# Padding moved into the score matmul; v, token normalisation and h's high part on ScalarE; projection bias by TensorE

### What does this kernel compute?

```python
def _adaln(x, c, Wss, bss):
    mu = jnp.mean(x, axis=-1, keepdims=True)
    var = jnp.mean((x - mu) ** 2, axis=-1, keepdims=True)
    h = (x - mu) * jax.lax.rsqrt(var + LN_EPS)
    ss = _linear(jax.nn.silu(c), Wss, bss)
    s, sh = jnp.split(ss, 2, axis=-1)
    return (1.0 + s)[:, None, :] * h + sh[:, None, :]

h = _adaln(x, t_vec, Wss1, bss1)
qkv = _linear(h, Wqkv, bqkv).reshape(B, L, 3, nh, hd)
...
scores = jnp.einsum('bhqd,bhkd->bhqk', q, k) / jnp.sqrt(jnp.asarray(hd, x.dtype))
scores = scores + attn_mask + attn_bias
scores = jnp.where(key_padding_mask[:, None, None, :], big_neg, scores)
w = jax.nn.softmax(scores, axis=-1)
attn_out = jnp.einsum('bhqk,bhkd->bhqd', w, v)
...
x = x + _linear(attn_out, Wproj, bproj)
h2 = _adaln(x, t_vec, Wss2, bss2)
m = _linear(jax.nn.gelu(_linear(h2, Wmlp1, bmlp1), approximate=False), Wmlp2, bmlp2)
return x + m
```

### Which lines change?

Padding: a 49th row of each half of `stack` holds ones on the q side and the padding score of each key on the k side, loaded for each batch from a small DRAM tensor; the bias tile is made once. On ScalarE: eviction and installation of v, the token normalisation of the attention stage (as scale and shift, the shift made on VectorE), and the high part of h. The projection's bias with b_v folded in is added by a matmul with ones; b_v is no longer added to v. The transposes of the attention output go to `attn_ps` and `job_x` in place of `job_x` and `job_y`.

```diff
-    ROWS = 3 * D
+    ROWS = 3 * D + 1
+    PAD_SCORE = -2.0 ** 127
...
+    pad_scores = nc.dram_tensor("pad_scores", (B, S), F32, kind="Internal").ap()
...
@@ sync
+            sp.wait_ge(pad_rows_ready, 2)
+            sp.dma_start(pad_scores, pad_rows[:, 1]).then_inc(pad_saved, 16)
+            for half in range(2):
+                row = 64 * half + 3 * D
+                for t in range(2):
+                    sp.dma_start(stack[row:row + 1, t, 0].bitcast(F32),
+                                 pad_rows[0:1, 0].unsqueeze(1).to_broadcast([1, HALF // 2, S])).then_inc(ones_placed, 16)
...
                     for half in range(2):
+                        row = 64 * half + 3 * D
+                        sp.dma_start(stack[row:row + 1, t, 1].bitcast(F32),
+                                     pad_scores[bass.ds(b, 1)].unsqueeze(1).to_broadcast([1, HALF // 2, S])
+                                     ).then_inc(stack_loaded[t], 16)
                         heads = slice(4 * half, 4 * half + 4)
@@ gpsimd
-            def add_b_proj(b):
...
+            pool.tensor_scalar(pad_rows[:, 1], pad_keys[:], PAD_SCORE, None, ALU.mult).then_inc(pad_rows_ready, 1)
...
-                    if u == 7 and not first and chunk is None:
-                        add_b_proj(b + 1)
@@ scalar
+            def normalize_x(i):
+
+                act.wait_ge(ln_shift, i + 1)
+                wait(act, x_transposed, i)
+                act.nop(nofuse=True)
+                xb = tokens[:, bass.ds(i, 1)].rearrange("p o t c -> p (o t) c")
+                for t in range(TT):
+                    act.activation(xhat[:, t], xb[:, t], ACT.Identity, scale=ln_rs[:, t:t + 1],
+                                   bias=ln_nm[:, t:t + 1]).then_inc(xhat_ready, 1)
...
+            def modulate_high(b):
+
+                act.wait_ge(x_transposed, b + 1)
+                wait(act, h_split, b)
+                wait(act, v_products, b)
+                act.nop(nofuse=True)
+                modulate_into(hT_hi, b, 0, h_rounded)
+
+            def evacuate_v(b):
+                act.wait_ge(v_products, b + 1)
+                wait(act, v_installed, b)
+                act.activation(v_next[:], job_x[:], ACT.Copy).then_inc(v_evacuated, 1)
+
+            def install_v(b):
+
+                act.wait_ge(v_evacuated, b + 1)
+                wait(act, attended, GROUPS * b)
+                act.activation(v_ones[:, :, :, 0:D], v_next[:].rearrange("p t (h d) -> p t h d", d=D),
+                               ACT.Copy).then_inc(v_installed, 1)
...
-                    if s == 3 and nxt2:
+                    if s == 2 and nxt2 and qk:
+                        normalize_x(b + 2)
+                    if s == 3 and cur and qk:
+                        install_v(b)
+                    if s == 3 and nxt:
+                        evacuate_v(b + 1)
+                    if s == 4 and nxt2:
+                        modulate_high(b + 2)
+                    if s == 5 and nxt2:
                         modulate(b + 2, b + 2, 0)
@@ vector
+            def shift_of(i):
+
+                dve.wait_ge(ln_rstd, i + 1)
+                wait(dve, xhat_ready, 2 * i)
+                dve.scalar_tensor_tensor(ln_nm[:], ln_mv[:, :, 0], -1.0, ln_rs[:], ALU.mult, ALU.mult).then_inc(ln_shift, 1)
...
-            def make_bias(b):
...
-            def evacuate_v(b):
...
-            def install_v(b):
...
-                ps = (job_x, job_y)[qt][:].rearrange("p a b -> p (a b)").rearrange("p (h e) -> p h e", e=32)
+                ps = (attn_ps, job_x)[qt][:].rearrange("p a b -> p (a b)").rearrange("p (h e) -> p h e", e=32)
...
                     if s == 2 and nxt2 and qk:
-                        ln_normalize(b + 2, b + 2)
+                        shift_of(b + 2)
...
-                    if s == 3 and cur and qk:
-                        install_v(b)
-                    if s == 3 and nxt:
-                        evacuate_v(b + 1)
...
-                    if s == 5 and nxt2:
-                        dve.wait_ge(v_products, b + 2)
-                        round_h(b + 2)
...
-                    if s == 7 and nxt:
-                        make_bias(b + 1)
@@ tensor
             def k_tiles(b):
-                pe.wait_ge(h_modulated, 2 * b + 2)
+                pe.wait_ge(h_split, b + 1)
...
                 if p % 4 == 0:
-                    pe.wait_ge(stack_loaded[p // 4], 16 * 6 * (b + 1))
+                    pe.wait_ge(stack_loaded[p // 4], 16 * 8 * (b + 1))
...
+                if g == 0:
+                    wait(pe, normalized, 2 * b)
...
+                    pe.matmul(job_y[:, t], ones_r[:], proj_bias[:], start=True, stop=False)
                     last = products(job_y[:, t], [(attnT_hi[:, c, rows], attnT_lo[:, c, rows], wproj_hi[:, c],
-                                                   wproj_lo[:, c]) for c in range(CT)])
+                                                   wproj_lo[:, c]) for c in range(CT)], begun=True)
```

More of the change, by code:

```diff
@@ L80, in build_block @@
         mod = sb("mod", [P, 8, B])
-        bias_cols = sb("bias_cols", [P, 20])
+        bias_cols = sb("bias_cols", [P, 22])
         b_qk_col, b_ss_col, b_1_col = bias_cols[:, 0:4], bias_cols[:, 4:12], bias_cols[:, 12:20]
-        b_v_row = sb("b_v_row", [P, H])
         b_proj_row = sb("b_proj_row", [P, H])
+        b_v_cols = sb("b_v_cols", [P, CT, P])
+        proj_bias = sb("proj_bias", [P, H], F32R)
+        ones_r = sb("ones_r", [P, P], F32R)
         b_2_row = sb("b_2_row", [P, H])
-        pad_keys = sb("pad_keys", [P, B, S], U8)
-        base_bias = sb("base_bias", [P, TT, S])
+        pad_keys = sb("pad_keys", [B, S], U8)
+        pad_rows = sb("pad_rows", [B, 2, S])
         bias = sb("bias", [P, TT, S])
+        mask_raw = sb("mask_raw", [P, TT, S])
         ln_st = sb("ln_st", [P, TT, 6])
@@ L93, in build_block @@
         ln_rs = sb("ln_rs", [P, TT])
+        ln_nm = sb("ln_nm", [P, TT])
         minus_half = sb("minus_half", [P, TT])
@@ L117, in build_block @@
         result = sb("result", [P, TT, H])
-        bias_rows = attn_t[0:20, 3, 0:P]
+        bias_rows = attn_t[0:22, 3, 0:P]
         cnd = attn_t[0:B, 0]
@@ L152, in build_block @@
         w_rounded, w_split = sem("w_rounded"), sem("w_split")
-        base_ready, bias_ready, bq_scaled = sem("base_ready"), sem("bias_ready"), sem("bq_scaled")
-        ln_stats, ln_moments, ln_var_eps, ln_rstd, xhat_ready = (sem(n) for n in (
-            "ln_stats", "ln_moments", "ln_var_eps", "ln_rstd", "xhat_ready"))
+        ld_pad, pad_rows_ready, pad_saved = sem("ld_pad"), sem("pad_rows_ready"), sem("pad_saved")
+        ones_placed = sem("ones_placed")
+        bias_ready, bq_scaled = sem("bias_ready"), sem("bq_scaled")
+        ln_stats, ln_moments, ln_var_eps, ln_rstd, ln_shift, xhat_ready = (sem(n) for n in (
+            "ln_stats", "ln_moments", "ln_var_eps", "ln_rstd", "ln_shift", "xhat_ready"))
+        b_v_ready, b_v_products, b_proj_ready = sem("b_v_ready"), sem("b_v_products"), sem("b_proj_ready")
         x_transposed, h_modulated, h_rounded, h_split = (sem(n) for n in (
@@ L168, in build_block @@
         n_transposed, n_rounded, n_split = sem("n_transposed"), sem("n_rounded"), sem("n_split")
-        proj_products, x_biased, x1_ready, x1_biased = (sem(n) for n in (
-            "proj_products", "x_biased", "x1_ready", "x1_biased"))
+        proj_products, x1_ready, x1_biased = (sem(n) for n in (
+            "proj_products", "x1_ready", "x1_biased"))
         up_products, gelu_ready, gelu_rounded, gelu_split = (sem(n) for n in (
@@ L194, in _ @@
             for t in range(TT):
-                sp.dma_start(base_bias[:, t], attn_bias[t * P:(t + 1) * P, :]).then_inc(ld_bias, 16)
-                sp.dma_start(bias[:, t], attn_mask[t * P:(t + 1) * P, :]).then_inc(ld_bias, 16)
+                sp.dma_start(bias[:, t], attn_bias[t * P:(t + 1) * P, :]).then_inc(ld_bias, 16)
+                sp.dma_start(mask_raw[:, t], attn_mask[t * P:(t + 1) * P, :]).then_inc(ld_bias, 16)
             sp.dma_start(wproj_raw, w_proj.rearrange("(t p) n -> p t n", p=P)).then_inc(ld_proj, 16)
@@ L242, in _ @@
                 save_parts(0, K_HI, j)
+            sp.wait_ge(pad_saved, 16)
             load_stack(0, first=True)
@@ L298, in _ @@
             rstd(0)
+            pool.memset(pad_rows[:, 0], 1.0).then_inc(pad_rows_ready, 1)
+            pool.wait_ge(ld_pad, 16)
+            pool.tensor_scalar(pad_rows[:, 1], pad_keys[:], PAD_SCORE, None, ALU.mult).then_inc(pad_rows_ready, 1)
+            rstd(1)
             split_weights(0, w1_raw[:, 0], w1_hi[:, 0], w1_lo[:, 0])
-            rstd(1)
             split_weights(1, w1_raw[:, 1], w1_hi[:, 1], w1_lo[:, 1])
@@ L345, in _ @@
             act.dma_start(cnd, cond).then_inc(ld_cond, 16)
+            act.dma_start(pad_keys[:], key_padding).then_inc(ld_pad, 16)
             for half in range(2):
@@ L348, in _ @@
                               b_qkv[0:2 * H].rearrange("(t m h d) -> h t m d", m=4, h=2, d=D)[half]).then_inc(ld_rows, 16)
```

(96 more changed lines are left out.)

35 lines of the change are left out of this document (9 added, 26 removed).

### What did one profiled run look like?

The page is one execution under the profiler, slowest core; times in us unless marked ns, Lnnn a source line. Parts: engine busy times, 40 slices in busy tenths (PEclk is TensorE's granted clock), DMA queues, the critical chain, the costliest instruction groups (busy, mean ns, idle before and its releaser), DMA issues.

```text
span 599.7 us, 19022 instructions
## 1 busy us (share of the span) xinstructions
PE 533.6 (89%) x6243; PEld 462.7 (77%) x6243; DVE 494.6 (82%) x1687; ACT 278.9 (47%) x570; POOL 345.2 (58%) x334
## 2 busy tenths in 40 slices
PE   3758898998998898898988988798999999999998
PEld 3746676776776776776766766577999999999998
DVE  6858999999999999999999999975566765776564
ACT  2305645555555556545555556464342243224230
POOL 1557888888779779779788788891121112112100
PEclk9957999999999999999999999899999999999999
DMA  8677487478577586685695684600000100100011
GB/s 297 194 154 112 114 119 151 113 106 145 118 114 149 108 129 134 110 141 124 107 152 117 112 140 110 87 20 1 19 18 17 35 17 17 35 17 17 17 35 37
DMA packets 39074, 56.35 MB, mean 94 GB/s; under 512 B 4968, under 2 KB 31752, under 8 KB 39048
## 3 DMA queue, kind: packets, MB, share of 16 engines
q1 hardware_dynamic: 38096, 54.55, 46.2%
q10 hardware_dynamic: 952, 1.47, 0.7%
HBM read 35.02 MB, written 20.97 MB: 93 GB/s over the span
## 4 chain that ended last, share of the span: by engine, by line
PE 38%; DVE 35%; issue 17%; DMA 5%; SPq 3%; DVEq 2%; ACT 0%
DVE shifted L616 20%; PE attn_ps L791 5%; PE attn_ps L790 5%; PE attn_ps L792 5%; DVE qk L589 3%; DVE row_max L616 3%; PE scores_ps L790 3%; PE scores_ps L791 3%; PE scores_ps L792 3%; PE trans_ps L790 3%; PE trans_ps L792 2%; PE trans_ps L791 2%; DMA bias<-in_mask_SxS_ff_dram 2%; DMA stack<-qk_parts 2%; DVE v_ones L608 2%
## 5 line engine op out<-in xcount | busy, mean ns | idle before, releaser
L290 POOL TENSOR_TENSOR shifted<-shifted,row_max 128x512 f32<-128x512 f32 x256 | 272.1, 1088 | 67.9 <-DVE row_max L616 67.0
L386 ACT ACTIVATE probs_t<-trans_ps 128x512 f32<-128x512 f32 x256 | 139.0, 595 | 136.3 <-PE trans_ps L856 134.6
L616 DVE CUSTOM_DVE_ANT_0 shifted<-scores_ps,bias 128x256 f32<-128x256 f32 x512 | 185.5, 417 | 13.9 <-PE scores_ps L840 10.4
L840 PE MATMUL scores_ps<-stack 48*128 48x256 f32 x512 | 66.9, 337 | 30.2 <-DVE row_max L616 21.8
L856 PE MATMUL trans_ps<-ident,shifted 64*128 64x64 f32 x2048 | 88.6, 226 | 0.9 <-issue 0.7
L363 ACT ACTIVATE hT<-job_y,mod 128x256 f32<-128x256 f32 x64 | 32.6, 560 | 118.3 <-PE job_y L799 110.9
L279 POOL TENSOR_TENSOR ln_rs<-ln_ve,minus_half 128x2 f32<-128x2 f32 x32 | 22.4, 700 | 111.7 <-DVE ln_ve L500 111.6
L856 PEld LDWEIGHTS trans_ps<-ident,shifted 64*128 64x128 f32 x2048 | 81.6, 142 | 3.6 <-issue 1.7
L840 PEld LDWEIGHTS scores_ps<-stack 48*128 48x128 f32 x512 | 41.3, 192 | 51.9 <-issue 46.5
L870 PE MATMUL attn_ps<-probs_t,v_ones 128*32 128x256 f32 x1024 | 70.3, 393 | 1.2 <-ACT probs_t L386 1.2
L790 PE MATMUL attn_ps<-w_hi,gelu_hi 128*128 128x256 f32 x240 | 68.6, 286 | 0.0
(11 more groups left out here) (136 smaller groups left out, 1254.8 us busy)
## 6 DMA issues: line engine op xcount, KB each, us to landing
stack<-qk_parts SPq DMA_DIRECT2D x192, 128.0 KB, 4.7
qk_parts<-qk SPq DMA_DIRECT2D x128, 128.0 KB
tokens<-in_x_dram SPq DMA_DIRECT2D x16, 256.0 KB, 5.3
out_dram<-result SPq DMA_DIRECT2D x15, 256.0 KB, 2.2
probs_t<-in_L_cond_Wmlp_dram SPq DMA_DIRECT2D x1, 1024.0 KB, 9.2
result<-in_L_cond_Wmlp_dram SPq DMA_DIRECT2D x4, 256.0 KB, 5.4
shifted<-in_L_cond_Wqkv_dram SPq DMA_DIRECT2D x1, 768.0 KB, 6.9
shifted<-in_L_cond_Wss_dram SPq DMA_DIRECT2D x1, 512.0 KB, 4.3
```

The lines of the kernel that those rows point to most:

```text
L290: pool.tensor_tensor(s, s, row_max[:, u, :].unsqueeze(2).to_broadcast([P, 2, S]), ALU.subtract).then_inc(shift_done, 1)
L386: act.activation(pair[:, :, 64 * half:64 * half + 64], trans_ps[half][:].rearrange("p j (t r) -> p (j t) r", r=64), ACT.Exp).then_inc(exp_ ...
L616: dve.tensor_tensor_reduce(out=shifted[:, u % 8, qt], in0=scores_ps[SCORE_BANKS[u]][:, qt], in1=bias[:, qt], scale=1.0, scalar=-FLT_MAX, o ...
L840: last = pe.matmul(scores_ps[SCORE_BANKS[2 * p + half]][:, qt], stack[rows, p // 4, 0, p % 4, qt * P:(qt + 1) * P], stack[rows, p // 4, 1, ...
```

### What were the times without the change?

| what | value |
|---|---|
| time, median of three runs | 601.68 us |
| time of the profiled execution, and its span | 601.5 us, 599.7 us |
| busy, TensorE (PE) | 533.6 us, 89% of the span |
| busy, VectorE (DVE) | 494.6 us, 82% |
| busy, GpSimd (POOL) | 345.2 us, 58% |
| busy, ScalarE (ACT) | 278.9 us, 47% |
| chain that ended last, by engine | PE 38%, DVE 35%, issue 17%, DMA 5%, SPq 3%, DVEq 2% |
| busy, TensorE, in the last 160 us (440 to 600 us) | 157.06 us |
| ScalarE, modulation of h, 128x256 (L363) | 64 times, 560 ns each |
| ScalarE, exponential, 128x512 (L386) | 256 times, 595 ns each |

### Faster or slower?

The kernel now needs 2.0% more time.

The changed kernel takes 613.61 us (median of four runs, 613.21 to 614.85), against 602.1 us for the kernel before in the same comparison: a ratio of 1.0202, with a 95% interval of 1.0171 to 1.0233. It is slower, by about 2%. The profiled execution took 613.39 us, with a span of 611.6 us.

What follows compares the result with a forecast made beforehand. VectorE was taken to bound the attention stage, then TensorE: at most 2.3 us a batch to win, less 1 us allowed, gives 1.3 us over 15 batches, 20 us. Forecast 582 us, between 567 and 597 us.

Steps and rivals of the forecast that it cites:

- 20 us saved in the attention stage: Attention stage: 1.3 us less per batch over 15 batches, 20 us in all.
- VectorE works 22.5 us of each: it bounds this stage.: Attention stage: VectorE, busy 22.5 us of each 23.1 us batch, sets the batch time.
- the 1.3 us that were forecast: Attention stage: a batch shortens by 1.3 us, from 23.1 to 21.8 us.
- The bound passes to it [TensorE], and 2.3 us a batch is the most there is to win.: Attention stage: VectorE falls to about 17.5 us a batch, TensorE at about 20.8 us then bounds; gain at most 2.3 us.
- I allow 1 us a batch for both: Attention stage: 1 us a batch of the possible gain lost to the DRAM path and TensorE's transposes waiting for ScalarE.
- the path through DRAM: Attention stage: eight saves, then twelve loads nearly fill a batch; two more loads per stack half precede the next scores.
- ScalarE's order: Attention stage: TensorE's transposes wait for ScalarE's in-order chain of exponentials, normalisation and v; shares the 1 us allowance.
- the estimated 0.4: Attention stage, VectorE: the added tiny shift costs about 0.4 us a batch, estimated from other tiny operations.
- The strongest way to the slower side: Attention stage: ScalarE's added work delays transposes over 2.5 us a batch; period 23.4 us, time 607 us; slower had chance 0.09.
- The setup, left as it was in the sum: Setup before the batches: its time was taken as unchanged, as was that of the MLP stage.
- The sums of work themselves: Attention stage, per batch: VectorE falls from 22.5 to about 17.5 us, ScalarE rises from 13.0 to about 16.4 us.

### Why was the prediction wrong?

The prediction was 582 us, from 20 us saved in the attention stage; the kernel takes 613.6 us, 2% more than before.

**The main cause.** Taking load off VectorE hardly shortened a batch, because TensorE's 20.5 us of work and its 2.6 us of waits for other engines' answers fill the same 23.1 us and did not shrink with it. With 2.4 us a batch less work on VectorE (normalisation and v put back on it, the rest of the change kept) TensorE had 20.6 us of work and 2.6 us of waits, and a batch took 23.18 us. What was left were the costs of the moves: a setup 6.0 us longer and, in about every second batch, TensorE at its half clock for some microseconds. With the token normalisation alone or v alone put back on VectorE in the batches, the kernel took 603.8 and 604.0 us. Of the span's 11.9 us, 6.0 us lie ahead of the first score and 7.0 us from there to the MLP's first result, less 1.1 us behind it. Five falls of the clock between 140 and 364 us make about 5.8 us of the 7.0, an estimate at 1.15 us each (periods of 24.5 us against 23.35 us without one).

**"VectorE works 22.5 us of each: it bounds this stage."** This step failed: VectorE was nearly full, but it was not the only limit. With the normalisation and v given back to VectorE in the batches and the rest of the change kept, VectorE worked 20.1 us a batch, and the period was 23.18 us, as good as the 23.10 us it had with 22.5 us of work. With the normalisation alone or v alone given back it worked 18.9 and 19.6 us, with periods of 22.76 and 23.04 us. Over 3.6 us of load the period moved by 0.5 us, and not with the load. TensorE, in contrast, was busy 20.5 to 20.9 us a batch in each kernel at the full clock, with 1.9 to 2.6 us of waits.

One rival to this reading was not run alone. All these kernels have the transposes of the attention output in their new place, and with normalisation and v both given back TensorE waits 0.6 us a batch for the normalised attention, which it did not do before; that wait may have taken back part of the relief. It does not by itself account for the 1.3 us that were forecast: with the normalisation alone given back this wait is down to 0.2 us a batch, and the period, with 0.5 us of waits for the stack's loads in it, is still only 0.3 us under that of the kernel before.

The Trainium skill, in Perfetto Trace Analysis, Identifying the Most-Contended Engine, says that the engine with the highest occupancy is the most contended (TensorE and the DMAs are judged by other measures), and to optimise it first; by that VectorE came first, at 234.07 of 240 us, and here the measurement decides against it. The Trainium skill, in Perfetto Trace Analysis, Optimization Strategies, also says to work on the engines that keep a waiting TensorE from going on; the waits in the trace before, 2.6 us a batch, are where that reading begins, and nearly all of them were for VectorE.

**"The bound passes to it [TensorE], and 2.3 us a batch is the most there is to win."** TensorE, with its waits, was as near a bound already. The 2.3 us were these waits, and waits are answers to its own work: it makes scores, another engine answers, it goes on. In the kernel before it waited 1.3 us a batch for VectorE's eviction of v, ahead of the transposes of the attention output. With that eviction on ScalarE it waited 1.0 us, and with it on a VectorE that had 3 us a batch to spare 1.1 us. Less load hardly made this answer come sooner. The row maxima did come sooner, by 0.4 us a batch, and the new wait for the normalised attention took that up.

**"I allow 1 us a batch for both"**, the path through DRAM and ScalarE's order. The path through DRAM was said to fill nearly a batch by itself; its saves and loads run from 248.19 to 263.40 us, 15.2 of 23.1 us. In the changed kernel it did not matter: with the padding row's loads left out of all batches but the first the period was 23.94 against 23.93 us. Only with the normalisation alone given back, in the shortest period of all, did TensorE wait 0.5 us a batch for the stack's loads. ScalarE's order did matter: its normalisation waits 1.8 us a batch for VectorE's shift, which takes 0.74 us and not the estimated 0.4, and the exponential and v wait behind it. Giving back either the normalisation or v took 10 us off (603.8 and 604.0 us) and kept the clock at 1.00 between 120 and 360 us. But with both given back it was 607.5 us, so these 10 us are not the prices of two waits that add up. The move that shortened a batch most was that of v alone: with the normalisation on VectorE, the period was 22.76 us with v on ScalarE and 23.18 us with v on VectorE. The strongest way to the slower side, as written, was this mechanism, with a period of 23.4 us and a time of 607 us. That is the period of the batches without a fall of the clock (23.35 us); it left out the clock and the setup.

**The clock.** The prediction took TensorE's clock as it was. In the changed kernel it fell from 2.4 to 1.2 GHz, in the batch whose stretches were read, after one in which TensorE had been busy 2.43 of 4 us, waiting for xhat and for v, and was back within some 4 us. Four kernels without one or both of these moves show no such fall between 120 and 360 us, and the two others with both moves, the old setup order or the padding loads left out, show five each; that the moves bring these falls on is shown so. The kernel before has one in its batches, at 380 to 388 us (0.79 granted), where the changed kernel has none. Why it came in about every second batch, with the same waits in all, and not in the kernel before after 2.62 of 4 us, is open. The Trainium skill, in TensorE: Matmul & The Clock Gate, Part 1, says that the throttled state is the default and activity releases it; by that, the trace agrees in the direction: the fall follows a thin stretch, and a dense one ends it.

**The setup, left as it was in the sum.** This failed by 6.0 us at the first score. ScalarE rounds q of batch 0 at 21.72 us in place of 16.20, behind a normalisation that waits 3.1 us and behind W1; and TensorE starts k of batch 1 at 35.08 us in place of 25.90, behind the new product of b_v and W_proj and VectorE's chain on it. Part of the 6.0 us is the clock: the granted clock was 0.57 from 24 to 40 us, and kernels with the same setup code had their first score at 38.0 to 40.4 us. With the old order put back alone the first score came at 37.4 us, 2.4 us earlier and no more than that spread, after a wait of 1.7 us for VectorE's chain on the projection's bias, which is work that the change adds. With normalisation and v back in the batches, the old order of the setup was worth 4.1 us more (603.35 against 607.47 us); alone, with the batches as changed, it was worth nothing (613.47 us), with more falls of the clock in the batches of its trace; that these ate up the gain is likely and not shown.

The sums of work themselves were close: VectorE at 18.6 us a batch (17.5 predicted), ScalarE at 15.9 us (16.4), which is 159.31 us times 23.93 over 240. The MLP stage changed by 1.1 us. What the padding row, the high part of h, the bias and the new place of the transposes are worth alone was not run apart; together, with the rest back in place, they give 603.35 us, a ratio of 1.0023 (0.9998 to 1.0047).

### What carries over to other kernels?

Where two engines, each working in order, are both busy for most of a pipelined stage, ask of the one that feeds the pipeline which instruction it waits for, and whether that answer comes late because the other engine is full or because it stands late in a chain; only the first can be cured by taking load away. A pass that is moved to an engine with time to spare brings its own waits into that engine's order, ahead of everything behind it. Price the setup and TensorE's clock as terms of their own when a change moves work there.

### What was not expected of the hardware?

A shift on 128x2 elements took VectorE 0.74 us in the batches and 0.15 to 0.16 us in the setup, in the same kernel. In all thirteen batches it ended within 0.02 us of the end of a subtraction that GpSimd ran beside it, as here, where two of them end at 259.72 us and the shift at 259.73 us:

```profile
257.68 2.04 POOL L306 TENSOR_TENSOR shifted<-shifted,row_max 128x512 f32<-128x512 f32 x2 [0.31 <-DVE row_max L670]
258.99 0.74 DVE L579 SCALAR_TENSOR_TENSOR ln_nm<-ln_mv,ln_rs 128x2 f32<-128x2 f32 x1
```

In the setup no such subtraction ran at the time. That the shift waits for it is the likely reading; no run took the subtraction away. The granted clock fell to half with no single wait of TensorE over 1.02 us in the batch concerned, and cost some 1.15 us each time. Leaving out the padding loads moved nothing in the steady state of the changed kernel, though they add 2.6 us of issue a batch to a queue that served the critical transfers.
